# Second-layer small products: two 512-column banks filled tile by tile instead of weight by weight

### What is the reference?

```python
def layer(h, w_self, w_neigh):
    neigh = A @ h
    return relu(h @ w_self.T + neigh @ w_neigh.T)

x = layernorm(x + x + A @ x)                 # pass 1
h = layer(x, w_self_0, w_neigh_0)            # pass 2
h = layer(h, w_self_1, w_neigh_1)            # pass 3
return layernorm(x + h)
```

### What was edited?

A tile is multiplied by all 256 columns of `w1t_sb` at once. Bank MA takes `g1` and `u` of tiles 0 and 1 of the group, MB those of tiles 2 and 3. ScalarE copies both halves of MA, VectorE both halves of MB, each in two instructions; whoever needs all of `g1` or `u` of a group now waits for both engines.

```diff
-            def copy_g1(g):
+            def copy_first(g):
                 act.wait_ge(g1u_done, g + 1)
-                nc.scalar.activation(g1[:, g * GT:(g + 1) * GT, :], ps[:, MA, :].rearrange("p (t d) -> p t d", t=GT),
-                                     ACT.Copy).then_inc(g1_copied, 1)
+                both = ps[:, MA, :].rearrange("p (t d) -> p t d", t=2)
+                tiles = slice(g * GT, g * GT + 2)
+                nc.scalar.activation(g1[:, tiles, :], both[:, :, 0:D], ACT.Copy)
+                nc.scalar.activation(rows[:, tiles, :], both[:, :, D:2 * D], ACT.Copy).then_inc(first_copied, 1)
...
-                    pe.wait_ge(g1_copied, g)
-                    pe.wait_ge(u_copied, g)
-                for part, bank in enumerate((MA, MB)):
-                    for t in range(GT):
-                        mm = pe.matmul(ps[:, bank, t * P:(t + 1) * P], hidden_t[g % 2][:, t * P:(t + 1) * P],
-                                       w1t_sb[:, part * D:(part + 1) * D], start=True, stop=True)
+                    pe.wait_ge(first_copied, g)
+                    pe.wait_ge(second_copied, g)
+                for t in range(GT):
+                    mm = pe.matmul(ps[:, (MA, MB)[t // 2], t % 2 * 2 * D:(t % 2 + 1) * 2 * D],
+                                   hidden_t[g % 2][:, t * P:(t + 1) * P], w1t_sb[:], start=True, stop=True)
                 mm.then_inc(g1u_done, 1)
...
             def peak_g1(g, dst):
-                dve.wait_ge(g1_copied, g + 1)
+                dve.wait_ge(first_copied, g + 1)
+                dve.wait_ge(second_copied, g + 1)
                 return nc.vector.tensor_reduce(dst, g1[:, g * GT:(g + 1) * GT, :], AX.XY, ALU.max,
                                                apply_absolute_value=True)
...
-            def copy_u(g):
+            def copy_second(g):
                 dve.wait_ge(g1u_done, g + 1)
-                nc.vector.tensor_copy(rows[:, g * GT:(g + 1) * GT, :], ps[:, MB, :].rearrange("p (t d) -> p t d", t=GT)
-                                      ).then_inc(u_copied, 1)
+                both = ps[:, MB, :].rearrange("p (t d) -> p t d", t=2)
+                tiles = slice(g * GT + 2, (g + 1) * GT)
+                nc.vector.tensor_copy(g1[:, tiles, :], both[:, :, 0:D])
+                nc.vector.tensor_copy(rows[:, tiles, :], both[:, :, D:2 * D]).then_inc(second_copied, 1)
...
-                            dve.wait_ge(u_copied, t // GT + 1)
+                            dve.wait_ge(first_copied, t // GT + 1)
+                            dve.wait_ge(second_copied, t // GT + 1)
```

More of the change, by code:

```diff
@@ L208, in graph_layers @@
         g1u_done = sem("g1u_done")
-        g1_copied = sem("g1_copied")
-        u_copied = sem("u_copied")
+        first_copied = sem("first_copied")
+        second_copied = sem("second_copied")
         g1_hi = sem("g1_hi")
@@ L412, in relu_h1 @@
                                      ACT.Relu).then_inc(h1_ready, 1)
-            def copy_g1(g):
+            def copy_first(g):
                 act.wait_ge(g1u_done, g + 1)
-                nc.scalar.activation(g1[:, g * GT:(g + 1) * GT, :], ps[:, MA, :].rearrange("p (t d) -> p t d", t=GT),
-                                     ACT.Copy).then_inc(g1_copied, 1)
+                both = ps[:, MA, :].rearrange("p (t d) -> p t d", t=2)
+                tiles = slice(g * GT, g * GT + 2)
+                nc.scalar.activation(g1[:, tiles, :], both[:, :, 0:D], ACT.Copy)
+                nc.scalar.activation(rows[:, tiles, :], both[:, :, D:2 * D], ACT.Copy).then_inc(first_copied, 1)
             def split_g1(g, col):
-                act.wait_ge(g1_copied, g + 1)
+                act.wait_ge(first_copied, g + 1)
+                act.wait_ge(second_copied, g + 1)
                 nc.scalar.activation(g1parts[:, g * GT:(g + 1) * GT, 0:D], g1[:, g * GT:(g + 1) * GT, :],
@@ L427, in _ @@
                 relu_h1(g)
-                copy_g1(g - 1)
+                copy_first(g - 1)
             for g in range(HELD, LAST):
-                copy_g1(g - 1)
+                copy_first(g - 1)
                 relu_h1(g)
-            copy_g1(LAST - 1)
+            copy_first(LAST - 1)
             act.wait_ge(scale_ready, 2)
@@ L437, in _ @@
             relu_h1(LAST)
-            copy_g1(LAST)
+            copy_first(LAST)
             act.wait_ge(scale_ready, 3)
@@ L577, in _ @@
                     if g == LAST and jg == 3:
-                        pe.wait_ge(u_copied, LAST)
+                        pe.wait_ge(second_copied, LAST)
                         spread_peaks(1, 2)
@@ L596, in _ @@
             pass3_part(1, most, 0)
-            pe.wait_ge(u_copied, GROUPS)
+            pe.wait_ge(second_copied, GROUPS)
             spread_peaks(1, 3)
@@ L621, in _ @@
             last_part(most, P3_BANKS[(TILES - 1) % 4]).then_inc(last_most, 1)
-            pe.wait_ge(g1_copied, GROUPS)
+            pe.wait_ge(first_copied, GROUPS)
             last_part(rest, MA).then_inc(pass3_done, 1)
@@ L821, in _ @@
                 sum_h1(g + 1)
-                copy_u(g)
+                copy_second(g)
                 peak_g1(g, peaks[:, g:g + 1])
             for g in range(HELD - 1, LAST):
-                copy_u(g)
+                copy_second(g)
                 ins = peak_g1(g, peaks[:, g:g + 1])
@@ L839, in _ @@
             sum_h1(LAST)
-            copy_u(LAST)
+            copy_second(LAST)
             link(peak_g1(LAST, bound[:, 3:4]))
```

### Where does the old version spend its time?

One profiled execution on the slowest core, in us unless ns is written; L12 is line 12 of the kernel. 1 busy time (PEld: TensorE's weight loads), 2 busy tenths in 40 slices (PEclk: granted clock), 3 DMA queues, 4 the chain that ended last, 5 costly groups with the idle time before them and its releaser, 6 DMA issues.

```text
span 398.5 us, 7167 instructions
## 1 busy us (share of the span) xinstructions
PE 372.3 (93%) x2840; PEld 280.1 (70%) x2840; DVE 236.2 (59%) x686; ACT 112.7 (28%) x165; POOL 0.9 (0%) x8
## 2 busy tenths in 40 slices
PE   0596899999999999999999999999999999999993
PEld 0485677767676676877754765455988888888883
DVE  4756336253431633336384547936359999999985
ACT  3663435427143162352501320014101000000010
POOL 0000000000000000000000000000000000000000
PEclk9999999999999999999999999999999999999998
DMA  7999999999899689795600000002030000000000
GB/s 295 423 419 417 421 420 419 422 396 365 340 339 389 266 323 416 285 371 214 246 22 5 2 0 2 0 2 85 22 107 28 2 28 26 29 2 26 29 34 22
DMA packets 13424, 76.28 MB, mean 191 GB/s; under 512 B 1488, under 2 KB 2512, under 8 KB 4944
## 3 DMA queue, kind: packets, MB, share of 16 engines
q1 hardware_dynamic: 11664, 73.41, 46.4%
q10 hardware_dynamic: 1728, 2.43, 1.7%
HBM read 71.63 MB, written 4.19 MB: 190 GB/s over the span
## 4 chain that ended last, share of the span: by engine, by line
PE 86%; DMA 8%; DVE 3%; ACT 1%; issue 1%; SPq 0%; ACTq 0%; DVEq 0%
PE ps L518 28%; PE ps L586 27%; PE ps L482 23%; PE ps L535 4%; DMA w1t_sb<-in_w_t 3%; DMA stage<-in_adj_t 3%; PE ps L502 2%; PE ps L509 2%; DMA rows<-in_x 2%; PE ps L493 1%; PE ps L608 1%; DVE a L703 1%; DVE xparts L711 1%; PE ps L466 0%; DVE gparts L753 0%
## 5 line engine op out<-in xcount | busy, mean ns | idle before, releaser
L482 PE MATMUL ps<-xparts,a 128*128 128x256 f16 x1024 | 121.3, 275 | 7.5 <-ACT a L339 5.2
L482 PEld LDWEIGHTS ps<-xparts,a 128*128 128x128 fp8e4 x1024 | 100.5, 99 | 29.4 <-ACT a L339 9.5
L518 PE MATMUL ps<-a,gparts 128*128 128x512 fp8e4 x512 | 116.4, 379 | 0.0
L586 PE MATMUL ps<-stage,a 128*128 128x256 f16 x992 | 109.1, 273 | 0.3 <-DVE rows L892 0.3
L586 PEld LDWEIGHTS ps<-stage,a 128*128 128x128 fp8e4 x992 | 97.0, 98 | 12.0 <-DVE rows L892 0.6
L518 PEld LDWEIGHTS ps<-a,gparts 128*128 128x128 f16 x512 | 50.0, 98 | 55.5 <-issue 2.9
L339 ACT ACTIVATE a<-stage 128x1024 fp8e4<-128x1024 int32 x42 | 43.4, 1050 | 18.9 <-DMA stage<-in_adj_t 18.9
L892 DVE SCALAR_TENSOR_TENSOR rows<-ps,inv,rows 128x128 f32<-128x128 f32 x124 | 43.1, 347 | 5.3 <-PE ps L586 5.2
L443 ACT ACTIVATE std<-mv,cols 128x1 f32<-128x1 f32 x32 | 9.4, 295 | 98.0 <-DVE mv L905 98.0
L703 DVE CAST a<-stage 128x1024 fp8e4<-128x1024 int32 x42 | 28.1, 686 | 11.0 <-DMA stage<-in_adj_t 10.8
L694 DVE TENSOR_TENSOR stage<-stage,a 128x2048 uint32<-128x2048 uint32 x14 | 32.1, 2290 | 0.2
(11 more groups left out here) (70 smaller groups left out, 207.7 us busy)
## 6 DMA issues: line engine op xcount, KB each, us to landing
stage<-in_adj_t SPq DMA_DIRECT2D x42, 1024.0 KB, 9.1
a<-in_adj_t SPq DMA_DIRECT2D x22, 1024.0 KB, 10.2
rows<-in_x SPq DMA_DIRECT2D x4, 512.0 KB, 5.7
x_dram<-rows ACTq DMA_DIRECT2D x8, 256.0 KB, 4.5
xparts<-x_dram SPq DMA_DIRECT2D x2, 1024.0 KB, 4.9
out<-rows SPq DMA_DIRECT2D x7, 256.0 KB, 2.0
out<-rows SPq DMA_DIRECT2D x4, 64.0 KB, 1.6
w1t_sb<-in_w_t ACTq DMA_DIRECT2D x1, 128.0 KB, 12.3
```

Source lines behind the costliest of these rows:

```text
L482: mm = pe.matmul(sums1(s)[:, t, :], a8[:, s, j, t * P:(t + 1) * P], xparts[:, j, :], start=(j == 0 and t % 2 == 0), stop=(j == TILES - 1), ...
L518: mm = pe.matmul(ps[:, acc_bank(g), :], gparts[:, j, part * D:(part + 1) * D], a8[:, g, j, :], start=(first and j == jg * GT and part == 0 ...
L586: mm = pe.matmul(ps[:, P3_BANKS[t % 4], part * 2 * D:(part + 1) * 2 * D], a8[:, t // GT, j, (t % GT) * P:(t % GT + 1) * P], g1parts[:, j, ...
```

### How fast was the old version?

| what | value |
|---|---|
| median of 3 runs | 400.53 us |
| the profiled execution, time / its span | 400.39 / 398.5 us |
| TensorE matmuls (PE), busy | 372.3 us, 93% of the span |
| VectorE (DVE) / ScalarE (ACT), busy | 59% / 28% |
| share of the chain that ended last: PE, of it L535 | 86%, 4% |
| copy of MA on ScalarE (L417), 128x512 float32, x8 | 597 ns each |
| copy of MB on VectorE (L815), 128x512 float32, x8 | 692 ns each |

### What did the forecast say?

TensorE was taken to set the pace from the end of pass 2 into pass 3, with copies costing nothing; 400.53 us less 0.4 us over eight groups gave 400.1 us, range 399.4 to 400.8 us.

### Faster or slower?

Change in run time: -0.21%.

The changed kernel takes 399.67 us (median of 15 runs, 399.23 to 400.56) against 400.48 us before (15 runs on the same chip): a ratio of 0.9979, 95% interval 0.9971 to 0.9986. It is 0.81 us faster, twice the 0.4 us of the forecast sum. The time lies inside the forecast range, but the ratio lies just past the 0.2% mark, in the case that was given a chance of 0.16, though its interval holds 0.998 as well. The profiled span is 397.8 us after 398.5 us.

The account below looks back on a forecast made before the run.

Parts of the forecast that it names:

- the forecast sum: Whole kernel: 400.53 us less about 0.4 us saved on TensorE over eight groups, giving 400.1 us.
- the forecast range: Whole kernel: a time between 399.4 and 400.8 us.
- the case that was given a chance of 0.16: Whole kernel: faster by over 0.2%, chance 0.16.
- What a group of small products saves on TensorE: End of pass 2 into pass 3: eight records of 0.215 us take 1.72 us, 0.06 us saved a group.
- Longer copies reach nothing: Bank copies beside TensorE's runs: VectorE's grows from 0.69 to about 0.85 us, ScalarE's by 0.2 us, delaying nothing TensorE awaits.
- So the copies cost nothing at the end: Last group: peaks set apart at 284.21 us, spread by TensorE at 285.43 us; 1.2 us to spare for 0.2 us more.
- the 0.2% that had the largest chance: Whole kernel: a time within 0.2% of the kernel before, chance 0.75.
- The strongest way to a slower kernel: Copies gate TensorE by 0.2 to 0.25 us in each of eight groups, near 402.1 us; slower by over 0.2%: 0.09.

### Why was the prediction right, and what it missed?

**What a group of small products saves on TensorE: right.** The prediction took 0.107 us for 128 columns from a 512-column float32 pair and put a 256-column record at 0.215 us, 0.06 us saved in each of eight groups, 0.4 us in all (eight times 0.06 us would be 0.48 us). Measured are 216 ns a record, 1.73 us a group where it was 1.78 us, and a stretch of 168.24 us from the first small products to the products of the last tile, 0.45 us less than the 168.69 us of the kernel before. With the 128-column products put back under the new copies that stretch was 168.69 us again. The weight loads were halved as well; what they brought lies within these 0.45 us, and no run sets it apart.

**Longer copies reach nothing: right, with the cost overstated.** The prediction let VectorE's copy grow from 0.69 to 0.85 us and ScalarE's by something like 0.2 us. VectorE's pair takes 0.76 us, as the second copy starts 0.07 us before the first has ended, and ScalarE's pair takes 0.66 us where the one copy took 0.60 us. The spread of the last peaks on TensorE still had 1.0 us to spare, and TensorE's wait for VectorE at the start of pass 3 is 0.30 us after 0.29 us.

**"So the copies cost nothing at the end", and the sum of 0.4 us: this step missed half of the gain.** It looked at how long the copies take and left out that they and their waits are instructions, 38 more on VectorE. The forecast range was wide enough for both halves; TensorE's 0.45 us alone would have given 400.03 us, inside the 0.2% that had the largest chance, and the other half, which the sum did not hold, carried the ratio to 0.9979, just past it. The main cause of the measured 0.81 us is in two parts: 0.45 us from TensorE's 256-column records, and 0.36 us because VectorE no longer stands still in the last tile. In the kernel before a gap of 0.3 us stood ahead of the residual sum of the last tile, (the `x + h` of the reference), in a chain where each instruction waits for the one ahead of it. The gap goes with the place in VectorE's program, not with the operation: with 39 instructions of waits that are long met added to VectorE in the kernel before, and nothing else changed, the end (from the products of the last tile to the start of the last normalisation) went from 7.26 to 6.91 us; with six such instructions the gap moved six instructions earlier in the tile, and the end kept 7.25 us; with 90 added to the changed kernel, which put the sum 128 instructions behind its old place, the gap was back ahead of it and the end was 7.26 us. The eight profiled executions show two lengths of the end and no third, 6.90 to 6.91 us without the gap and 7.25 to 7.26 us with it. The changed kernel has 38 more instructions ahead of the last residual sum, so the place falls two tiles earlier, where VectorE still has to wait for TensorE's next tile; this is luck of the count, not a merit of the copies.

**What makes VectorE stand still** there was not isolated. The transfers of the kernel before between 393 and 395 us, in 40 slices (first line) and by queue, have one of kind "instruction" on q14, a slice of 0.05 us in the 24th place, at 394.15 us, 0.6 us behind the end of the gap:

```profile
GB/s 328 0 0 0 0 0 0 0 0 0 0 0 0 0 0 0 0 0 0 0 0 0 0 164 0 0 0 0 0 0 0 0 0 0 0 0 0 0 51 174
...
q14 instruction: 1, 0.01, 1.7%
```

The kernel before with six instructions of met waits has one 0.6 us behind its gap in the last tile too, and another 0.66 us behind the stop of 0.37 us that it shows ahead of the first sum of pass 3; the changed kernel has none on q14 between 391 and 394.5 us. In the kernel before q14 has nine such transfers, each of 8,192 bytes. Seven of them start when VectorE has begun 56, 183, 323, 451, 577, 704 and 834 instructions, 126 to 140 apart; the other two, at 80.73 and 298.49 us, keep no such step. That fits a step from one block of instructions to the next, in which the block after that is asked for. The Trainium skill, "Runtime: NRT & Kernel Launch", section "Instruction fetch mechanics", says that an engine's instructions are refilled in blocks of 16 KiB, 256 instructions, and that crossing a boundary is "mostly hidden". Here the gap came back after 128 instructions and the transfers on q14 are half that size, so the measured spacing is the one to go by; and the 0.36 us in the last tile were not hidden. That the gap is the fetch of instructions stays an inference: no run changed the fetch and nothing else.

**The strongest way to a slower kernel** that the prediction named, copies that hold TensorE back in each group and give 402.1 us, did not happen: between 219 and 286 us none of TensorE's matmuls waits on a copy.

### What carries over to other kernels?

Where a float32 product reads the same weights for two column ranges, read the cost of a column from the longest record of the trace first: here all but 4 ns of a 128-column record were columns, and that bounded the gain at 0.55 us before anything was built. When a change adds or takes away instructions on an engine that ends the kernel alone, look at the last few microseconds of the chain that ended last for "issue" gaps of some tenths of a microsecond (time in which the engine waited for nothing that the profile shows), before and after. Here such a gap belonged to a place in the program, so a few added waits moved it, and its 0.36 us said nothing about the idea of the change. Compare stretch by stretch between fixed points of the timeline: kernels that share a stretch repeated it within 0.02 us here, while the runs of the kernel before spread over 1 us.

### What did the runs show of the hardware that was not expected?

VectorE's stream of instructions stood still for about 0.36 us at places 128 instructions or a multiple of it apart (ahead of the residual sum of the last tile as instruction 832 of the kernel before, and as 960 of the changed kernel with 90 instructions of met waits more; ahead of instructions 320 and 832 of the kernel before with six more). It showed where each instruction waits for the one ahead of it, or where TensorE was waiting for the instruction itself. In the changed kernel instruction 832 is the fourth sum from a bank in tile 29, in VectorE's timeline:

```profile
385.92 0.15 DVE L737 SCALAR_TENSOR_TENSOR std<-std,quot 128x1 f32<-128x1 f32 x1
386.04 0.35 DVE L898 SCALAR_TENSOR_TENSOR rows<-ps,inv,rows 128x128 f32<-128x128 f32 x1
...
388.43 0.35 DVE L898 SCALAR_TENSOR_TENSOR rows<-ps,inv,rows 128x128 f32<-128x128 f32 x1 [0.89 <-PE ps L588]
```

No gap is seen there: this sum starts 0.12 us after the instruction ahead of it. And VectorE has 0.89 us to wait for TensorE behind it anyway.

A wait that stands as an instruction of its own behind the event that releases the engine cost 0.10 us on the chain: two such instructions made the stretch of TensorE 0.19 and 0.20 us longer, three 0.28 and 0.29 us. Met waits added ahead of pass 3 changed how the waits of its first sum were packed into instructions (that sum has one wait instruction of its own ahead of it in the kernel before, long done when TensorE releases it, and two that run after the release with 39 instructions added), so even they were not free.
